# Edge stage of a graph network: node sums with the messages as the stationary matrix, written straight to 128x24

## What was changed

The node sums take the message tile as the stationary matrix (128x128) and the one-hot tile as the moving one (24 columns). The result is 128x24 at once, in banks 1 and 7 by turns, and VectorE adds it to `agg_all` from there. The copy on ScalarE and the turning matmul are left out, with their semaphores; before it writes a bank, TensorE waits until the window of two blocks before has been added.

```diff
-        sums = arena[0:WIN, 9920:9920 + D]
...
-        BEGUN = 3
+        WIN_BANK = (1, 7)
...
             def sum_nodes(i, v):
 
                 passed(pe, msg_ready, i, v)
+                passed(pe, win_added, i, v, back=2)
                 for j in range(J):
-                    last = pe.matmul(ps[0:WIN, 1, 0:D], oh_e[v][:, j, :], msg[:, j * P:(j + 1) * P],
+                    last = pe.matmul(ps[:, WIN_BANK[v % 2], 0:WIN], msg[:, j * P:(j + 1) * P], oh_e[v][:, j, :],
                                      start=(j == 0), stop=(j == J - 1))
                 last.then_inc(sums_ready[v], 1)
-
-            def window(i, v):
-
-                passed(pe, sums_out, i, v)
-                passed(pe, win_added, i, v, back=1)
-                pe.matmul(ps[:, 7, 0:WIN], sums, ident_f[0:WIN, 0:WIN], start=True, stop=True).then_inc(win_ready[v], 1)
...
                 messages(i, v, first)
-                if not first:
-                    window(*at(i, v - 1))
...
-            def take_sums(i, v):
-                passed(act, sums_ready, i, v)
-                act.activation(sums, ps[0:WIN, 1, 0:D], ACT.Copy).then_inc(sums_out[v], 1)
...
             def add_window(i, v, b):
-                passed(dve, win_ready, i, v)
+                passed(dve, sums_ready, i, v)
                 passed(dve, win_added, i, v, back=1)
-                dve.tensor_tensor(agg_all[:, bass.ds(b, WIN)], ps[:, 7, 0:WIN], agg_all[:, bass.ds(b, WIN)], ALU.add
+                dve.tensor_tensor(agg_all[:, bass.ds(b, WIN)], ps[:, WIN_BANK[v % 2], 0:WIN], agg_all[:, bass.ds(b, WIN)], ALU.add
                                   ).then_inc(win_added[v], 1)
```

More of the change, by code:

```diff
@@ L240, in build @@
         sums_ready = [sem(f"sums_ready{v}") for v in range(SLOTS)]
-        sums_out = [sem(f"sums_out{v}") for v in range(SLOTS)]
         part_sum = sem("part_sum")
         part_added = sem("part_added")
-        win_ready = [sem(f"win_ready{v}") for v in range(SLOTS)]
         win_added = [sem(f"win_added{v}") for v in range(SLOTS)]
@@ L993, in _ @@
                 sum_nodes(NB // SLOTS - 1, SLOTS - 1)
-                window(NB // SLOTS - 1, SLOTS - 1)
             phase_end(pe, 6)
@@ L1223, in message_relu, with step @@
                 act.activation(msg, msg, ACT.Relu).then_inc(msg_ready[v], 1)
-            def take_sums(i, v):
-                passed(act, sums_ready, i, v)
-                act.activation(sums, ps[0:WIN, 1, 0:D], ACT.Copy).then_inc(sums_out[v], 1)
-            def step(i, v, left=2, first=False):
-                if not first:
-                    take_sums(*at(i, v - 1))
+            def step(i, v, left=2):
                 if left >= 2:
@@ L1276, in _ @@
                 hidden_relu(0, 0, first=True)
-                step(0, 0, first=True)
-                for v in range(1, SLOTS + 1):
+                for v in range(SLOTS + 1):
                     step(*at(0, v))
@@ L1297, in _ @@
                     step(NB // SLOTS - 1, v, left=SLOTS - 1 - v)
-                take_sums(NB // SLOTS - 1, SLOTS - 1)
             phase_end(act, 6)
```

## The program it belongs to

```python
m_input = concatenate([x[src], x[dst], edge_attr_64])       # 100000 x 320
h = relu(m_input @ W1 + b1)                                 # 100000 x 128
messages = relu(h @ W2 + b2)                                # 100000 x 128
agg = segment_sum(messages, dst)                            # 3125 x 128
updated = x + relu(agg @ Wn + bn)
x = layernorm(x + layernorm(updated) * gamma + beta)
```

## The kernel as it stood

| what | value |
|---|---|
| time, median of 3 runs | 1868.16 us |
| the profiled execution's own time: its span | 1867.8 us |
| busy over the span: PE, DVE, ACT, POOL | 85%, 41%, 38%, 41% |
| 1000 to 1200 us: PE busy, POOL busy | 193.31 us, 151.26 us |
| 1000 to 1200 us: gathers (L669), granted TensorE clock | 160, 0.99 |
| 1100 to 1200 us and 1300 to 1400 us: gathers | 80 and 80 |
| idle of POOL between two gathers, in the timeline at 1004 to 1010 us | 0.30 us, 0.94 to 0.95 us busy |
| weight load of a 128x128 f32 matrix (L907), mean of one | 196 ns |
| DVE bias add (L1651), ACT relu (L1223), mean of one | 692 ns, 630 ns |
| ACT copy of the sums (L1227), x196 | 52.1 us, 266 ns each |

### Its profile

One profiled execution on the slowest core, in us unless ns is written; L12 is line 12 of the kernel. 1 busy time (PEld: TensorE's weight loads), 2 busy tenths in 40 slices (PEclk: granted clock), 3 DMA queues, 4 the chain that ended last, 5 costly groups with the idle time before them and its releaser, 6 DMA issues.

```text
span 1867.8 us, 33710 instructions
## 1 busy us (share of the span) xinstructions
PE 1584.5 (85%) x10288; PEld 1027.3 (55%) x10289; DVE 758.1 (41%) x2774; ACT 708.7 (38%) x1406; POOL 763.3 (41%) x798
## 2 busy tenths in 40 slices
PE   2777777998997788889999998999999899563995
PEld 1444445444455566666666766667666676331444
DVE  7988895113223322233324324333332333376004
ACT  4666664002001344445445445444544444302001
POOL 4000000000000677777777777777777777100000
PEclk9999997999998899999999999999999999785998
DMA  1000000000002433333333333333333333000001
GB/s 56 0 0 0 0 0 3 1 1 14 26 0 75 125 83 81 82 85 83 83 80 87 83 80 86 81 84 80 86 83 81 82 83 84 13 5 3 0 0 35
DMA packets 158369, 93.99 MB, mean 50 GB/s; under 512 B 120529, under 2 KB 143824, under 8 KB 158296
## 3 DMA queue, kind: packets, MB, share of 16 engines
q0 software_dynamic: 25088, 51.43, 10.6%
q1 hardware_dynamic: 133208, 41.60, 9.2%
HBM read 86.44 MB, written 6.52 MB: 50 GB/s over the span
## 4 chain that ended last, share of the span: by engine, by line
PE 39%; POOL 8%; issue 6%; DVE 6%; DMA 6%; ACT 2%; SPq 1%; DVEq 1%; POOLq 0%; ACTq 0%
POOL arena L669 8%; PE ps L915 6%; PE ps L907 6%; PE ps L900 6%; PE ps L788 6%; PE ps L888 4%; DMA arena<-x_w1a,idx 4%; PE ps L896 3%; PE ps L964 3%; PE ps L923 2%; DVE arena L1505 1%; DMA arena<-in_edge_attr 1%; DVE stats L1495 1%; ACT arena L1257 1%; ACT arena L1255 1%
## 5 line engine op out<-in xcount | busy, mean ns | idle before, releaser
L669 POOL DMA_INDIRECT arena<-x_w1a,idx x784 | 744.4, 949 | 830.0 <-issue 803.7
L788 PE MATMUL ps<-adj,arena 128*128 (+2 forms) x1575 | 316.2, 363 | 14.9 <-DVE arena L1470 8.1
L788 PEld LDWEIGHTS ps<-adj,arena 128*128 128x128 bf16 x1575 | 146.1, 99 | 179.5 <-issue 29.3
L915 PEld LDWEIGHTS ps<-arena 128*24 128x24 f32 x1568 | 145.9, 103 | 157.3 <-issue 100.9
L1651 DVE TENSOR_TENSOR arena<-ps,bias_b 128x512 f32<-128x512 f32 x196 | 135.6, 692 | 215.1 <-PE ps L907 215.1
L722 PE MATMUL ps<-arena 128*128 128x300 bf16 x784 | 165.1, 296 | 63.1 <-DVE arena L1457 63.1
L907 PE MATMUL ps<-w_c,arena 128*128 128x128 f32 x1568 | 211.8, 279 | 0.0
L915 PE MATMUL ps<-arena 128*24 128x128 f32 x1568 | 207.5, 275 | 2.4 <-ACT arena L1223 2.2
L1111 ACT ACTIVATE adj<-ps 128x300 f32 x392 | 166.9, 450 | 97.4 <-PE ps L727 91.9
L1646 DVE TENSOR_TENSOR arena<-win_i,drel 128x96 f32<-128x96 f32 x196 | 50.6, 258 | 375.0 <-PE ps L915 369.6
L900 PE MATMUL ps<-arena 88*128 88x512 f32 x392 | 201.9, 596 | 0.3 <-ACT arena L1213 0.3
(11 more groups left out here) (164 smaller groups left out, 1374.9 us busy)
## 6 DMA issues: line engine op xcount, KB each, us to landing
arena<-in_edge_attr SPq DMA_DIRECT2D x196, 128.0 KB
arena<-x_w1a,idx POOLq DMA_INDIRECT x784
arena<-x_w1b SPq DMA_DIRECT2D x196, 12.0 KB
x_spill<-arena SPq DMA_DIRECT2D x1, 1600.0 KB, 7.7
x_w1a<-arena SPq DMA_DIRECT2D x6, 256.0 KB, 2.3
x_w1b<-arena SPq DMA_DIRECT2D x6, 256.0 KB, 2.7
arena<-x_spill SPq DMA_DIRECT2D x6, 256.0 KB
out_x<-arena SPq DMA_DIRECT2D x3, 512.0 KB
```

What stands on the lines that cost most here:

```text
L669: pool.indirect_dma_start(out=z_e[v][:, j * D:(j + 1) * D], out_offset=None, in_=xa_d[:, :], in_offset=bass.IndirectOffsetOnAxis(ap=idx[:, ...
L788: last = pe.matmul(ps[:, u, 0:w], parts[q][:, k, :], adj[:, k, bass.ds(c0, w)], start=(k == 0 and q == 0), stop=(k == NT - 1 and q == 2))
L915: last = pe.matmul(ps[0:WIN, 1, 0:D], oh_e[v][:, j, :], msg[:, j * P:(j + 1) * P], start=(j == 0), stop=(j == J - 1))
```

## Timing with the edit

The edit hardly moved the run time (-0.18%).

The changed kernel takes 1865.68 us (median of 20 runs, 1863.33 to 1867.63); the kernel before took 1868.63 us beside it (20 runs). The ratio is 0.9982, with a 95% interval of 0.9975 to 0.9988: 3.4 us less (2.2 to 4.7). The profiled run took 1864.37 us at a span of 1862.6 us. In every run that has both numbers the span is 1.8 to 1.9 us shorter than the device time, so the span of 1867.8 us before stands for some 1869.7 us of device time (an estimate), and not for the median. The two traces thus differ by 5.2 us and the medians by 3.4: one trace more or less carries a microsecond or two of chance.

What follows compares the result with a forecast made beforehand. GpSimd's gather issue was taken to bound the edge stage. Copy (0.27 us), turning matmul (0.41), semaphore time and three sums 0.1 us shorter were to take about 1.7 us off: 1866.5 us, 1862.5 to 1870 in 8 of 10 cases.

Steps and rivals of the forecast that it cites:

- GpSimd's gathers set the pace, TensorE waits: Edge stage: 980 of its 982 us are GpSimd's own issue time, 1.254 us per gather, which the change leaves alone.
- TensorE waits 73 us, so it has nearly 0.4 us to spare per block: Edge stage: TensorE waits 73 us in all at the matmul needing gathered rows, leaving under 0.4 us to spare per block.
- The slower case that was feared: Sums in each block: 0.22 us per pair, 1.7 us instead of 1.31, TensorE limits, about 1880 us; slower by over 0.2%: 0.08.
- TensorE gains 0.4 us per block: Each 5.0 us block: no turning matmul (0.33 us), sums 0.9 us instead of 0.98; 80 us in all, becoming longer waits.
- What is left is the end of the stage: After the last gather: beyond at most 2 us of GpSimd's lateness, only the stage's end can shorten the time.
- The end of the stage is 1.7 us shorter: After the last gather: copy (0.27 us), turning matmul (0.41 us), some semaphore time and shorter sums take about 1.7 us off.
- Three groups of sums 0.1 us shorter each: End of the stage: three groups of sums each take 0.1 us less, part of the 1.7 us.

## Afterwards

### Why the prediction was right about the stage and missed a part of the gain

The forecast was 1866.5 us, 1.7 us less than before. Measured were 1865.68 us and a ratio of 0.9982, 3.4 us less, inside the range and within 0.2%.

**The main cause.** The time hardly moved, as GpSimd's gathers set the pace of the edge stage: with one gather in four left out the new form is 95 us faster there than the old, but with all of them it took 981.0 us instead of 982.1 from the first gather to the last. Of the 3.4 us that did come off, about 2.0 are a stall of TensorE behind the edge stage: the shorter program moves it out of the path, and the stretch from the last addition of the stage to the first update operation fell from 9.57 to 7.59 us. With unused instructions alone, put into a branch never taken, the kernel before lost the stall (7.64 us, ratio 0.9991, 0.9982 to 1.0), and the changed kernel got it back (9.65 us, ratio 0.9989, 0.998 to 0.9999). The traces show the 2 us; the times agree, but are too coarse to show them alone. The ratio of 0.9989 is what the change does without this luck: 2.1 us less (0.2 to 3.7). It lies near the 1.7 forecast, but not by the terms of the forecast, as the steps below show.

**GpSimd's gathers set the pace, TensorE waits.** Right. The gathers took 982.1 us from first to last before and 981.0 after; TensorE's wait for them rose from 30.5 to 108.7 us. With one gather in four left out, TensorE became the limit, and the new form was 98.8 us faster than the old (1738.7 against 1837.5 us), 95 us of it in the stage.

**TensorE waits 73 us, so it has nearly 0.4 us to spare per block.** Too much. The 73 us add the wait of the weight loads (42.5 us) to that of the matmuls (30.5 us) for the same gathers, and the two overlap. With one gather in four left out, the old form went from 982.1 to 944.8 us from first to last gather: 37 us to spare, 0.19 per block. The slower case that was feared would have come sooner than the forecast held.

**TensorE gains 0.4 us per block.** The right kind of term, a little too small: 0.48 us per block where it shows, with three gathers of four. Eight loads of 128x128 with 24 columns behind each take 0.81 us behind other work, not the forecast 0.9, where eight loads of 24 columns with 128 columns behind took 0.98, and the turn of 0.33 us is gone. The feared 0.22 us per pair did not come: 0.10 us, 0.13 from a standstill (1.07 for eight).

**"What is left is the end of the stage."** This step failed: it took the code behind the stage as fixed. The trace of before held the 1.59 us stall, as idle time of TensorE with no releaser, and the forecast did not ask what a shorter program does to it.

**The end of the stage is 1.7 us shorter.** The terms do not add up to it: the copy (0.27), the turn (0.41) and three times 0.1 us make 0.98, and the other 0.7 was left to semaphores. The copy and the turn were right in size, with under 0.1 us of semaphores around them. With the new form for the last block alone, the path from the last sums to the last addition fell from 1.95 to 1.21 us. In the profiled run of the changed kernel the gain was given back: the same path took 2.05, since the sums ran at 1.2 GHz, 1.92 us for eight instead of 1.07.

**Three groups of sums 0.1 us shorter each.** Wrong for two of the three. The first takes 0.81 us instead of 0.98. The other two wait for the relu, and from a standstill the new ones take 1.07 us at the full clock where the old took 1.05 to 1.07.

What stays open is what the other 1.4 to 2.1 us are made of. The two traces offer 1.1 us between the first and the last gather, 0.9 us by which TensorE was late for the last gather before (its first use came 3.6 us behind the gather's start, and 2.7 in the changed kernel), and 0.2 us from there to the last addition. But the kernel before with unused instructions, which runs the same work, was not late (2.6 us), and the changed kernel with its clock at the lower level for longer took 13.1 us from there to the last addition where it had taken 10.3. One trace each does not separate a microsecond. With a 24x24 matmul back in every block the changed kernel took 1868.61 us beside 1866.13 of the kernel before, about 4 us more than its returned stall accounts for. Its runs at a granted clock of 0.940 or more took 1865.5 us at most and the others up to 1873.0, so TensorE's load and clock can reach the time; that the work which TensorE is spared gave a part of the 3.4 us is not excluded.

### What to carry to other kernels

Find the engine whose spacing does not move, however idle it looks: in the middle of the stage GpSimd was busy for 76% of the time, but one gather started 1.25 us after the other, and TensorE at 97% was the one that had slack, though little: 0.19 us in a block of 5.0. Do not add the waits of a weight load and of its matmul, as both show the same wait. When a change off the critical path still moves the time by one or two microseconds, look for "issue" gaps in code that was not touched, and shift the program with instructions in a branch never taken before crediting the change. Work taken off TensorE can lower its clock where it matters, at the drain of a stage, so price the end of a stage at both levels.

### What the runs showed of the hardware

- A stall of TensorE of 1.4 to 1.6 us (2.26 us in the old form with three gathers), followed by about 0.4 us more until its pace is back (2.0 us in the stretch), lies at a fixed place of its program. It left the update matmuls with 24 unused instructions ahead of them in the kernel before, and entered them with 32 in the kernel after. The Trainium skill, "Runtime: NRT & Kernel Launch", section "Instruction fetch mechanics", says that instructions are fetched in blocks of 256, that crossing a block's boundary is mostly hidden, and that a taken branch out of the fetched pages stalls. The positions here agree with a boundary at a fixed place; it was not hidden, 8 to 14 instructions behind the point to which the program jumps over the unused block. That the stall is this fetch is argued; the runs show only that it depends on the place.
- The changed kernel and its two relatives were at 1.2 GHz before the stage's last addition, the three kernels with the old form in the loop were not: the granted clock in their windows from 1600 to 1605 us shows 0.62, 0.54 and 0.50 against 1.00, 0.91 and 1.00. With three gathers of four it is the same: the last sums took 1.90 us in the new form and 1.05 in the old. TensorE had been idle more in the 5 us from 1590 (busy 3.52 us after, 5.00 before). The Trainium skill, "TensorE: Matmul & The Clock Gate", Part 1, ties the clock to how busy the engine has been of late, and this trace agrees.
- An f32 load of a 128x128 matrix shows 196 ns and one of 128x24 shows 102 to 103 ns, but loads follow one another every 0.10 us when only 24 columns stream behind each.
